# Layer-0 attention: V stationary in column quarters, the softmax sums by a block of ones, and a reordered round

### What is the reference?

```python
def attention0(h, c, mask):            # 16 heads of 16, 256 queries, 64 keys, per batch
    q, k, v = heads(h @ Wq.T + bq), heads(c @ Wk.T + bk), heads(c @ Wv.T + bv)
    s = where(mask, clip(q @ k.T / 4, -50, 50), -10000)
    p = softmax(clip(s, -50, 50))
    d = rs * ((p @ v).merge() @ Wo.T + bo)       # rs = clip(residual_scale, 0, 0.3)
    return layernorm(d) * gamma + beta

x = x + attention0(layernorm(x), ctx, mask0)     # x: 8 x 256 x 256, ctx: 8 x 64 x 256
x = x + moe0(layernorm(x))    # 128 experts, 48 kept, top 8, at most 96 tokens each, inner size 96
x = x + attention1(layernorm(x), ctx)            # 16 query heads, 4 key heads, ALiBi, no clip
x = x + moe1(layernorm(x))                       # 8 experts, top 2, inner size 128
```

### What does the change do?

The product with V has V as the stationary operand: for each of the eight pairs of heads a block of 128 x 32, whose result of 32 partitions goes to one quarter of bank 3, with the 256 queries of `prob` as the moving operand. The result stands transposed already, with head dimensions on partitions. The sums come from eight more matmuls with a stationary 128 x 32 block of ones that picks two of its columns. They are copied to SBUF, transposed, inverted by VectorE, broadcast over 16 columns by ScalarE into `spread`, transposed back to bank 5, and multiplied onto the product. V has no columns of ones in layer 0. In the round, counts, transposes of the weights and positions of a batch stand one round later, at its start; transposes of rows and logits stand after the product with V. TensorE's loop over rounds 5 to 7 is unrolled. Layer 1 changes only in its semaphore counts.

```diff
+    for m in range(2):
+        for a in range(2):
+            c[CTX * a:CTX * a + CTX, C_ONES + 32 * m + 2 * m + a] = 1.0
...
-        NV, NK, NW = BATCH * PAIRS * 2 * VW, KC * BATCH * CTX, KC * D
+        NV, NK, NW = BATCH * PAIRS * 2 * DH, KC * BATCH * CTX, KC * D
         early = sb("early", [P, NV + NK + 2 * NW])
-        v_blk = [early[:, 0:NV].rearrange("p (b r a v) -> p b r a v", b=BATCH, r=PAIRS, a=2),
+        v_blk = [early[:, 0:NV].rearrange("p (b r a d) -> p b r a d", b=BATCH, r=PAIRS, a=2),
                  sb("v_blk1", [P, BATCH, PAIRS, 2, VW])[:]]
...
+        den0 = sb("den0", [P, SEQ])
+        rden0 = sb("rden0", [P, ST, KC, PAIRS])
+        spread = sb("spread", [P, ST, KC, PAIRS, DH])
...
-            def b_attT(b):
-                at_least(act, S["att_T"], b + 1)
+            def b_den(b):
+                at_least(act, S["pv_mm"], 2 * b + 2)
+                at_least(act, S["den0_T"], b)
+                act.activation(den0[:], banks[1][:, 0:SEQ], ACT.Copy).then_inc(S["den0_set"], 1)
                 at_least(act, S["o_mm"], b)
-                act.activation(attT[:].rearrange("p k s -> p (k s)"), banks[5][:, :], ACT.Copy)\
-                    .then_inc(S["attT_set"], 1)
+                act.activation(attT[:].rearrange("p k s -> p (k s)"), banks[3][:, :], ACT.Copy)\
+                    .then_inc(S["num_set"], 1)
+
+            def b_spread(b):
+                at_least(act, S["rden0_set"], b + 1)
+                at_least(act, S["spread_mm"], b)
+                act.activation(spread[:].rearrange("p j m h d -> p (j m h) d"),
+                               rden0[:].rearrange("p j m h -> p (j m h)")[:, :, None]
+                               .broadcast_to([P, ST * HEADS, DH]), ACT.Copy).then_inc(S["spread_set"], 1)
 
...
                 if 1 in stages:
                     b_exp(b - 1, 0)
                     b_exp(b - 1, 1)
-                if 3 in stages:
-                    c_w(b - 3)
-                if 2 in stages:
-                    c_hT(b - 2)
-                if 1 in stages:
                     b_exp(b - 1, 2)
                     b_exp(b - 1, 3)
-                if 2 in stages:
-                    c_exp(b - 2)
-                if 1 in stages:
-                    b_attT(b - 1)
+                if 3 in stages:
+                    c_wT(b - 3)
+                    c_w(b - 3)
+                if 1 in stages:
+                    b_den(b - 1)
+                if 2 in stages:
+                    c_hT(b - 2)
                 if 0 in stages:
                     a_hsT(b)
-                if 2 in stages:
-                    c_wT(b - 2)
+                if 1 in stages:
+                    b_spread(b - 1)
                 if 0 in stages:
                     a_q(b)
+                if 2 in stages:
+                    c_exp(b - 2)
 
...
-            def b_pv(b, j):
+            def b_pv(b):
 
                 at_least(pe, S["clip_set"], 4 * b + 4)
-                if j == 0:
-                    at_least(pe, S["att_set"], 2 * b - 1)
-                else:
-                    at_least(pe, S["w_set"], 2 * (b - 1))
-                for r in range(PAIRS):
-                    mm = pe.matmul(banks[PV_BANK[j]][:, 2 * VW * r:2 * VW * r + 2 * VW], prob[:, r % 4, r // 4, P * j:P * j + P],
-                                   v_blk[0][:, b, r].rearrange("p a d -> p (a d)"), start=True, stop=True)
-                mm.then_inc(S["pv_mm"], 1)
-
-            def b_T(b):
-                at_least(pe, S["att_set"], 2 * b + 2)
+                at_least(pe, S["num_set"], b)
+                at_least(pe, S["rden0_set"], b)
+                for m in range(KC):
+                    ones = cst[:, C_ONES + 32 * m:C_ONES + 32 * m + 32]
+                    for g in range(4):
+                        rows = slice(32 * g, 32 * g + 32)
+                        num = pe.matmul(banks[3][rows, SEQ * m:SEQ * m + SEQ],
+                                        v_blk[0][:, b, 4 * m + g].rearrange("p a d -> p (a d)"), prob[:, g, m, :],
+                                        start=True, stop=True)
+                    if m == KC - 1:
+                        num.then_inc(S["pv_mm"], 1)
+                    for g in range(4):
+                        rows = slice(32 * g, 32 * g + 32)
+                        den = pe.matmul(banks[1][rows, 0:SEQ], ones, prob[:, g, m, :], start=m == 0,
+                                        stop=m == KC - 1)
+                den.then_inc(S["pv_mm"], 1)
+
+            def b_denT(b):
+                at_least(pe, S["den0_set"], b + 1)
+                for j in range(ST):
+                    mm = pe.transpose(banks[1][:, SEQ + P * j:SEQ + P * j + P], den0[:, P * j:P * j + P], ident)
+                mm.then_inc(S["den0_T"], 1)
+
+            def b_spread(b):
+
+                at_least(pe, S["spread_set"], b + 1)
                 at_least(pe, S["delta_set"], b)
-                for j in range(ST):
-                    for k in range(KC):
-                        mm = pe.transpose(banks[5][:, SEQ * k + P * j:SEQ * k + P * j + P], att[:, j, P * k:P * k + P], ident)
-                mm.then_inc(S["att_T"], 1)
+                for m in range(KC):
+                    for j in range(ST):
+                        mm = pe.transpose(banks[5][:, SEQ * m + P * j:SEQ * m + P * j + P],
+                                          spread[:, j, m].rearrange("p h d -> p (h d)"), ident)
+                mm.then_inc(S["spread_mm"], 1)
 
...
                 first = isinstance(b, int) and b == 1
+                if 1 in stages:
+                    b_s(b - 1, 0)
+                    b_s(b - 1, 1)
+                if first:
+                    values(1)
+                if 3 in stages:
+                    c_count(b - 3)
                 if 4 in stages:
                     d_slots(b - 4, 0)
-                if 1 in stages:
-                    b_s(b - 1, 0)
-                    b_s(b - 1, 1)
-                    if first:
-                        values(1)
-                if 4 in stages:
-                    d_slots(b - 4, 1)
                 if 1 in stages:
                     b_s(b - 1, 2)
                 if first:
                     values(2)
+                if 3 in stages:
+                    c_wT(b - 3)
                 if 1 in stages:
                     b_s(b - 1, 3)
-                if 2 in stages:
-                    c_T(b - 2)
-                    c_l(b - 2)
                 if first:
                     values(3)
                     pe.wait_ge(S["v_set"], 8)
-                    pe.wait_ge(S["vblk_ones"], 4)
-                if 1 in stages:
-                    b_pv(b - 1, 0)
-                    b_pv(b - 1, 1)
-                if 2 in stages:
-                    c_count(b - 2)
-                if 1 in stages:
-                    b_T(b - 1)
+                if 4 in stages:
+                    d_slots(b - 4, 1)
+                if 3 in stages:
+                    c_pos(b - 3)
+                if 1 in stages:
+                    b_pv(b - 1)
+                if 2 in stages:
+                    c_T(b - 2)
                 if 0 in stages:
                     a_T(b)
-                if 2 in stages:
-                    c_wT(b - 2)
-                if 1 in stages:
-                    b_o(b - 1)
+                if 1 in stages:
+                    b_denT(b - 1)
                 if 0 in stages:
                     a_q(b, 0)
+                if 2 in stages:
+                    c_l(b - 2)
+                if 1 in stages:
+                    b_spread(b - 1)
+                if 0 in stages:
                     a_q(b, 1)
-                if 2 in stages:
-                    c_pos(b - 2)
+                if 1 in stages:
+                    b_o(b - 1)
 
...
-            with pe.Fori(5, BATCH) as b:
+            for b in range(5, BATCH):
                 body(b)
...
-            def b_att(b, j):
-                at_least(dve, S["pv_mm"], 2 * b + j + 1)
-                at_least(dve, S["att_T"], b)
-                src = banks[PV_BANK[j]][:, 0:HEADS * VW].rearrange("p (h v) -> p h v", v=VW)
-                r = rden[:, j].rearrange("p r a -> p (r a)")
-                dve.reciprocal(r, src[:, :, DH]).then_inc(S["rden_set"], 1)
-                at_least(dve, S["rden_set"], 2 * b + j + 1)
-                dve.tensor_tensor(att[:, j, :].rearrange("p (h d) -> p h d", d=DH), src[:, :, 0:DH],
-                                  r[:, :, None].broadcast_to([P, HEADS, DH]), ALU.mult).then_inc(S["att_set"], 1)
+            def b_rden(b):
+                at_least(dve, S["den0_T"], b + 1)
+                at_least(dve, S["spread_set"], b)
+                src = banks[1][:, SEQ:2 * SEQ].rearrange("p (j g n) -> p j g n", j=ST, g=4)[:, :, :, 0:4]
+                dve.reciprocal(rden0[:].rearrange("p j m (g a) -> p j g m a", a=2),
+                               src.rearrange("p j g (m a) -> p j g m a", a=2)).then_inc(S["rden0_set"], 1)
+
+            def b_att(b):
```

(173 more changed lines are left out.)

### Where does the old version spend its time?

How to read it: one execution, slowest core, us unless ns; L and a number is a source line. 1 busy time by engine, 2 the same in 40 slices (tenths; PEclk the granted TensorE clock), 3 DMA queues, 4 the chain that set the end, 5 groups by cost and what they waited for, 6 DMA issues and landing times.

```text
span 723.7 us, 11315 instructions
## 1 busy us (share of the span) xinstructions
PE 589.3 (81%) x3480; PEld 495.7 (68%) x3480; DVE 425.6 (59%) x1271; ACT 180.8 (25%) x391; POOL 264.3 (37%) x323
## 2 busy tenths in 40 slices
PE   4878999999994794765752286999999999999995
PEld 2666988888783573654641154788888879797985
DVE  4455786677766431121228354678777777868574
ACT  1122223222221021111110030424242424243330
POOL 5122221222301476777777431232232323231222
PEclk9866656656665797577786575899999999999998
DMA  5288011000001377567644440000000000000000
GB/s 180 76 264 268 11 33 33 5 27 32 15 18 33 114 205 194 134 154 185 130 66 44 112 128 4 0 2 15 1 16 1 14 0 14 14 2 16 1 16 14
DMA packets 34575, 46.93 MB, mean 65 GB/s; under 512 B 6830, under 2 KB 28342, under 8 KB 34534
## 3 DMA queue, kind: packets, MB, share of 16 engines
q1 hardware_dynamic: 24998, 35.47, 15.5%
q0 software_dynamic: 7680, 10.33, 8.4%
q10 hardware_dynamic: 1856, 0.63, 0.3%
HBM read 32.47 MB, written 13.92 MB: 64 GB/s over the span
## 4 chain that ended last, share of the span: by engine, by line
PE 35%; DMA 12%; issue 10%; POOL 6%; DVE 4%; ACT 1%; POOLq 0%; SPq 0%; DVEq 0%; ACTq 0%
PE bank L91 6%; PE bank L93 5%; PE bank L92 5%; PE bank L1146 4%; PE bank L1168 3%; DMA sum_scratch<-y_a,give 3%; DMA sum_scratch<-x_all,give 3%; DMA sum_scratch<-y_b,give 3%; PE bank L1186 2%; POOL act_low L579 2%; POOL sum_scratch L527 2%; PE bank L1148 1%; PE bank L1080 1%; DMA late<-sum_scratch 1%; PE bank L1161 1%
## 5 line engine op out<-in xcount | busy, mean ns | idle before, releaser
L579 POOL TENSOR_TENSOR act_low<-act,act_high 128x256 fp32r<-128x256 f32 x64 | 47.0, 735 | 113.9 <-DVE act_high L1772 113.9
L91 PE MATMUL bank<-hT,gu_all_cut 128*128 128x256 f32 x256 | 75.7, 296 | 0.0
L92 PE MATMUL bank<-hT_low,gu_all_cut 128*128 128x256 f32 x256 | 72.7, 284 | 0.0
L93 PE MATMUL bank<-hT,late_cut 128*128 128x256 f32 x192 | 54.6, 284 | 0.0
L902 PEld LDWEIGHTS bank<-early,prob 128*128 128x128 f32 x256 | 52.2, 315 | 1.5 <-DVE early L1487 1.5
L902 PE MATMUL bank<-early,prob 128*128 128x34 f32 (+1 forms) x256 | 52.2, 387 | 1.1 <-DVE early L1487 1.1
L802 ACT ACTIVATE silu<-bank 128x256 f32<-128x256 f32 x64 | 23.9, 384 | 116.8 <-PE bank L93 116.8
L91 PEld LDWEIGHTS bank<-hT,gu_all_cut 128*128 128x128 f32 x256 | 49.2, 192 | 2.2 <-issue 2.0
L1784 DVE SCALAR_TENSOR_TENSOR delta<-bank,share_c,delta 128x256 f32<-128x256 f32 x112 | 48.8, 477 | 1.7 <-PE bank L93 1.1
L92 PEld LDWEIGHTS bank<-hT_low,gu_all_cut 128*128 128x128 f32 x256 | 49.3, 193 | 0.2
L1768 DVE TENSOR_TENSOR act<-silu,bank 128x256 f32<-128x256 f32 x64 | 26.8, 419 | 35.9 <-ACT silu L802 35.3
(11 more groups left out here) (237 smaller groups left out, 1453.0 us busy)
## 6 DMA issues: line engine op xcount, KB each, us to landing
late<-in_gu SPq DMA_DIRECT2D x8, 768.0 KB, 4.9
late<-in_down SPq DMA_DIRECT2D x8, 384.0 KB, 5.0
x_all<-in_gu SPq DMA_DIRECT2D x4, 768.0 KB, 5.6
sum_scratch<-zrow SPq DMA_DIRECT2D x18, 128.0 KB, 1.9
x_all<-in_x SPq DMA_DIRECT2D x8, 256.0 KB, 2.9
gu_all<-in_gu SPq DMA_DIRECT2D x8, 256.0 KB, 7.9
sum_scratch<-x_all SPq DMA_DIRECT2D x8, 256.0 KB, 2.1
rows_scratch<-h_rows SPq DMA_DIRECT2D x8, 256.0 KB, 2.2
```

Source lines behind the costliest of these rows:

```text
L91: pe.matmul(out, left[0].bitcast(F32R), right[0].bitcast(F32R), start=start, stop=False)
L92: pe.matmul(out, left[0].bitcast(F32R), right[1].bitcast(F32R), start=False, stop=False)
L93: return pe.matmul(out, left[1].bitcast(F32R), right[0].bitcast(F32R), start=False, stop=stop)
L579: pool.tensor_tensor(act1_low[e % 2][:].bitcast(F32R), act1[e % 2][:], act1_high[e % 2][:], ALU.subtract)\
```

### How fast was the old version?

| | |
|---|---|
| three runs | 716.65, 724.06 and 731.24 us, median 724.06 |
| the profiled execution | 725.49 us, span 723.7 us |
| busy TensorE, VectorE, ScalarE, GpSimd | 589.3, 425.6, 180.8, 264.3 us |
| mean granted TensorE clock | 0.805 |

### Faster or slower?

New time over old: 0.9662, so faster.

| | before | after |
|---|---|---|
| runs | 716.65 to 731.24 us, median 724.56 (4 runs) | 695.6 to 699.6 us, median 697.52 (4 runs) |
| ratio | | 0.9662, 95% interval 0.9573 to 0.9752 |
| span of the profiled execution | 723.7 us | 693.8 us |
| start of the first product with V | 28.64 us | 28.84 us |
| start of the last (eighth) product | 201.82 us | 175.17 us |

The ratios, here and in the experiments, compare fast runs alone (the 731.24 us here and three of the ten runs of the last experiment are left out), with runs of the kernel before that were taken alongside, whose medians were 720.13 and 719.72 us for the experiments.

A forecast was written before the change was run, and what follows sets the result against it. The prediction took TensorE to set the pace of the attention rounds; less TensorE work and fewer waits, against a longer chain, counted as 3 us a round, 24 us over 8 rounds: 724 - 24 = 700 us, range 685 to 717.

The forecast's parts named there:

- TensorE sets the pace: Attention rounds, about 90 to 215 us: TensorE busy 24.59 of 26 us, against 17.70 for VectorE and 6.57 for ScalarE.
- Column quarters overlap as row quarters do: Product with V: matmuls in different column quarters overlap, four sets of 0.5 to 0.9 us, 2.0 to 3.6 us in all.
- The transposes of the sums: TensorE's work in each round: transposing the sums adds 0.5 us.
- The waits ahead of transposes and logits: TensorE's waits in each round, 0.74 us ahead of transposes and 0.69 us ahead of logits, mostly go.
- A longer chain, mostly covered: Behind the product, copy through multiply, with other TensorE work between links; VectorE nearly as full; 3 us a round counted as gain.
- the sum: Per round: TensorE's work shrinks by 2.8 to 4.4 us, waits mostly go, longer chain stands against; 3 us counted.
- The other side: Product with V: no quarter overlap, 16 matmuls take 7.6 to 14.2 us, about 748 us; slower by over 2%: chance 0.06.

The follow-up runs named there:

- the last experiment: Kernel after with the chain behind the product packed together, only the next batch's row transposes between its links: 726.5 us (10 runs), ratio 1.0037 to the kernel before.

### Why was the prediction right, and what it left out?

The main cause of the gain: the product of the probabilities with V, on an engine that set the pace of eight rounds, went from 6.91 to 3.5 us a round, because matmuls that write different partition quarters run at once, and the reordered round kept the chain that the new form brings under other matmuls. The mean distance from product to product fell from 24.7 to 20.9 us and the kernel from 724.6 to 697.5 us. Neither half does it alone: the new product in the old order took 736.8 us (1.0225 of the time before), the new order with the old product and the unrolled loop 727.6 us (1.0108).

A second cause is TensorE's clock behind the product. With the new product's matmuls issued quarter by quarter the stage took 6.8 us, as long as the old one, and the kernel still took only 711.6 us (0.9848); against the old product in the same order a full round was 2.1 us shorter, and the clock right behind the product was 1.00 in place of 0.51. In that run two quarters still overlapped; the step from two to all four gave another 2.0 us a round (0.9848 to 0.9662), about half of what the new product gains over the old one in the new order. Why the clock comes back sooner behind the new product is not shown.

- **TensorE sets the pace.** Right. It was busy for 23.9 of 25.4 us a round before, and nearly all of the change came through its busy time.
- **Column quarters overlap as row quarters do, 2.0 to 3.6 us for the stage.** Right: 3.5 us, near the upper bound because the stage runs at half clock (0.52); in the first round, at 1.00, it took 1.9 us. The transposes of the sums, put at 0.5 us, took 0.38 us. The overlap was shown by the same matmuls issued quarter by quarter: 6.8 us for the stage and 711.6 us for the kernel. The Trainium skill states in "TensorE: Matmul & The Clock Gate", section "Why this matters for your kernels", that outputs placed on different 32-partition slices land in distinct column groups, with 2.38 times for three of them. The trace agrees, and shows four at once: 0.85 us for four fp32 matmuls of 256 columns, where a single one took up to 3.57 / 4 = 0.89 us with the full width.
- **The waits ahead of transposes and logits, 0.74 and 0.69 us, mostly go.** In size this missed. Those two go in the rounds shown, but others of 0.47 us (for the copied rows) and 0.66 us (for the multiplied product) come, and in single rounds 1.2 and 2.5 us for the normalized rows. Idle time rose from 1.5 to 1.9 us a round, and over the six full rounds from 1.7 to 2.3 us.
- **A longer chain, mostly covered, with 3 us a round left.** The measured mean of seven distances is 3.84 us, 26.9 us in all where 24 were forecast for eight rounds; a full round gained 3.5 us, and the first distance 5.6 us, as work moved out of it. I took the cover as given, when it is what the gain hangs on: with the same pieces packed behind the product and only the next rows' transposes between them, the kernel takes 726.5 us, about 27 us more than after by the ratios. In the round looked at, 2.5 us of its waits were the chain's and 2.0 us came from the queries' copy and the selection, which that order laid open too.
- **The clock was not in the sum.** The same matmuls ran at a granted clock of 0.64 a round before and 0.80 after, and logits and output projection fell by 1.0 and 1.6 us in the round compared. In the other direction, the third and fourth group of scores no longer overlap, 1.87 and 2.07 us against 2.08 together where the clock is low. The sum left out this gain and this loss and counted waits as saved that came back in other places; these offset each other in part, so that the forecast of 700 us is nearer than its terms is partly luck.
- **The other side, no overlap and 748 us.** The overlap held. The likelier way to a slower kernel was the order with its chain, which I had in the sum and not as a rival: the new product in the old order took 736.8 us, and with the counts a round later in that order 749.3 us, both with the chain open and with other waits besides (for the selection, the normalized rows, the copy of the queries).

What stays open is how much of the loss with the chain packed together comes from its waits and how much from the clock. With idle stretches of 0.5 to 1.2 us before it, the output projection ran at 0.54 and took 3.5 us; in the kernel after it took 1.99 us at 1.00, behind a wait of 0.66 us. No run held one of the two fixed, and none opened the chain without another wait.

### What carries over to other kernels?

When a product has a short free side (V with 34 columns for two heads here), make that operand the stationary one and give its outputs to different partition quarters, in an issue order that changes the quarter with every matmul; issued quarter by quarter, the same work here took twice as long (6.8 against 3.5 us). Before paying for it with a chain over other engines, count the links and lay an independent piece of the pacing engine's work between each two of them: the product saved 3.4 us a round, and the order with the chain packed together cost 4.5 us a full round. When a piece moves, see what it covered in its old place: the output projection had covered the copy of the queries, 1.06 us. And look at what the old long stage was hiding: the wait of the counts for the selection was 0.4 to 0.7 us behind the 6.9 us product and 1.7 to 3.3 us behind the 3.5 us one in the same order.

### What did the runs show of the hardware beyond what I expected?

- Two neighbouring groups of matmuls in different column quarters overlap even when they are issued as blocks: the sums of one quarter and the product of the next started in the same 10 ns (92.56 us), and the stage took 6.8 us, not the 11 us of one after another at low clock.
- The old product, with 128-column weight loads for 34 moving columns, takes 6.9 us at a granted clock of 0.50 and 3.89 us in the first round, where the clock was 0.95. The new one takes 3.5 us at 0.52 and 1.9 us in the first round, at 1.00 (four starts 0.43 to 0.45 us apart).
- In the rounds looked at but for the first, the product ran at 0.50 to 0.55 of the clock, before and after. What differed was how soon it came back: right behind the product after (1.00 from 115.1 to 121.2 us, 0.87 from 157.7 to 164.0 us), only in or behind the output projection before (0.50 from 124.1 to 137.9 us). The length of the stage does not explain it: in the new order the clock was 0.51 over 8.45 us behind the old product of 7.0 us, and 1.00 over 7.8 us behind the new one issued quarter by quarter, of 6.8 us. The order has a part in it, as behind the new product in the old order it was 0.70 from 108.7 to 116.3 us.
